# A new table of turns and of fillers for two interleaved sequences in a four-layer transformer kernel

## The diff under test

The four lists of turns are new throughout (they sum to the same 731, 586, 513 and 119 turns), the two strings of fillers are new, and GpSimd now waits for the small inputs ahead of this block in both sequences, where it did so for sequence 0 alone. The 20 fillers at the start of the program stay.

```diff
-TURNS = [[3, 2, 2, 1, 9, 6, 5, 4, 4, 2, 1, 2, 2, 2, 2, 7, 4, 2, 3, 7, 4, 2, 5, 2, 2, 1, 2, 4, 5, 2, 2, 3, 2, 2, 2, 2,
...
-          2, 1, 3, 2, 1, 1, 1, 3, 5, 8, 4, 2, 4, 6, 1, 8, 1, 8, 25, 5, 2],
...
-         [3, 2, 1, 2, 1, 1, 5, 5, 4, 5, 2, 2, 2, 4, 2, 4, 2, 4, 4, 5, 9, 3, 3, 11, 5, 3, 9, 2, 2, 2, 2, 2, 2, 2, 2]]
-
-HUMS = ['01111111110011111111010000010011010111111000',
-        '11000100011101111111011101100111100101111011']
+TURNS = [[1, 4, 3, 6, 6, 5, 2, 4, 1, 4, 1, 2, 1, 2, 2, 4, 8, 1, 2, 2, 4, 2, 2, 1, 1, 2, 1, 6, 2, 7, 1, 2, 1,
...
+          2, 1, 3, 1, 2, 3, 1, 1, 1, 4, 2, 35],
...
+         [1, 4, 3, 3, 3, 4, 4, 3, 4, 2, 2, 4, 2, 13, 2, 2, 15, 17, 6, 2, 6, 2, 5, 2, 2, 1, 5]]
+
+HUMS = ['11111111111111111111111111111111111111111111',
+        '11111111111111111111111111011111111111111111']
...
         def constants_pool(pool, name, z):
+            if name == "L0_attn_ff":
+                pool.wait_ge(small_in, 16 * SMALL)
             if name == "L0_attn_ff" and z.i == 0:
-                pool.wait_ge(small_in, 16 * SMALL)
```

## The program it belongs to

```python
# x: 16 sequences of 128 tokens x 128; ctx_1024: 77 keys per sequence; each core: NB = 2 sequences
x = x + _L0_attn_ref(_layernorm(x), ...)            # 16 heads, window; then a feed-forward with two norms
x = x + _L0_xattn_ref(_layernorm(x), ctx_1024, ...) # cross attention, mask
x = x + _L0_ffn_ref(_layernorm(x), ...)             # 8 experts, top 1, hidden 512
x = x + _L1_attn_ref(_layernorm(x), ...)            # attention with rotary positions
x = x + _L1_xattn_ref(_layernorm(x), ctx_1024, ...)
x = x + _L1_ffn_ref(_layernorm(x), ...)             # 3 blocks: linear, norm, gelu, linear
x = x + _L2_attn_ref(_layernorm(x), ...)            # sparse attention
x = x + _L2_xattn_ref(_layernorm(x), ctx_1024, ...) # 16 heads of 64
x = x + _L2_ffn_ref(_layernorm(x), ...)             # low rank
x = x + _L3_attn_ref(_layernorm(x), ...)            # linear attention
x = x + _L3_xattn_ref(ctx_1024, ctx_1024, _layernorm(x), ...)
x = x + _L3_ffn_ref(_layernorm(x), ...)             # 8 experts, top 2, hidden 256
```

## Baseline

| | |
|---|---|
| time, median of 3 runs | 342.19 us (341.81 to 342.24) |
| span of the profiled execution, slowest core | 340.5 us (cores 333.3 to 340.5) |
| TensorE matmuls busy | 293.5 us (86%), 1925 instructions |
| VectorE / ScalarE / GpSimd busy | 206.8 / 155.1 / 34.5 us |
| mean granted TensorE clock of that core | 0.862 |
| chain that ended last, by engine | PE 60%, DVE 20%, ACT 9%, issue 4%, DMA 3% |
| fillers in the program (ones in HUMS) | 28 + 29 = 57 of 88 |

### One profiled run, no edit

One profiled execution on the slowest core, in us unless ns is written; L12 is line 12 of the kernel. 1 busy time (PEld: TensorE's weight loads), 2 busy tenths in 40 slices (PEclk: granted clock), 3 DMA queues, 4 the chain that ended last, 5 costly groups with the idle time before them and its releaser, 6 DMA issues.

```text
span 340.5 us, 5471 instructions; the slowest of 8 cores (333.3 to 340.5 us)
## 1 busy us (share of the span) xinstructions
PE 293.5 (86%) x1925; PEld 206.7 (61%) x1925; DVE 206.8 (61%) x713; ACT 155.1 (46%) x447; POOL 34.5 (10%) x71
## 2 busy tenths in 40 slices
PE   8279878889999987998998987798899888978985
PEld 3036555569989983555663454446667674748874
DVE  2367569645776548865543348996368233547986
ACT  1036556633776850474753112744366543233331
POOL 1120140030000000000001111001024110000000
PEclk9859999956999998997895559996999975597998
DMA  6499980000000006300000000000000000000000
GB/s 147 157 329 333 312 309 7 2 0 0 2 2 2 2 0 231 142 1 0 2 2 1 0 0 1 2 0 2 0 2 2 2 0 0 0 2 0 3 0 15
DMA packets 4352, 17.14 MB, mean 50 GB/s; under 512 B 1123, under 2 KB 2019, under 8 KB 3558
## 3 DMA queue, kind: packets, MB, share of 16 engines
q1 hardware_dynamic: 4326, 16.81, 14.8%
HBM read 16.68 MB, written 0.13 MB: 49 GB/s over the span
## 4 chain that ended last, share of the span: by engine, by line
PE 60%; DVE 20%; ACT 9%; issue 4%; DMA 3%; POOL 2%; SPq 1%; DVEq 0%; ACTq 0%
PE ps L457 8%; PE ps L468 6%; PE ps L877 5%; PE ps L878 5%; PE ps L849 5%; PE ps L409 3%; DMA idx_i<-in_idx 3%; PE ps L477 3%; PE ps L414 3%; PE ps L1072 2%; DVE acc L1030 2%; PE ps L423 1%; DVE p L538 1%; DVE val L986 1%; PE ps L1286 1%
## 5 line engine op out<-in xcount | busy, mean ns | idle before, releaser
L392 POOL TENSOR_TENSOR rstd<-ve,neghalf 128x1 f32<-128x1 f32 x36 | 19.9, 552 | 253.5 <-DVE ve L388 253.5
L457 PE MATMUL ps<-masked 128*128 128x512 f32 (+1 forms) x80 | 40.1, 598 | 4.1 <-DVE masked L609 4.1
L877 PE MATMUL ps<-xnT,w_all 128*128 128x128 f32 x192 | 41.3, 299 | 1.3 <-DVE hT L989 1.3
L878 PE MATMUL ps<-xnT,w_all 128*128 128x128 f32 x192 | 40.0, 293 | 0.0
L849 PE MATMUL ps<-w_all,hT 128*128 128x128 f32 x192 | 33.4, 286 | 4.5 <-DVE acc L1030 4.3
L877 PEld LDWEIGHTS ps<-xnT,w_all 128*128 128x128 f32 x192 | 31.6, 207 | 3.0 <-DVE hT L989 1.8
L917 ACT ACTIVATE sg<-ps,gate_half 128x128 f32<-128x128 f32 x64 | 24.2, 378 | 18.2 <-PE ps L878 17.9
L878 PEld LDWEIGHTS ps<-xnT,w_all 128*128 128x128 f32 x192 | 31.9, 208 | 0.0
L534 DVE TENSOR_REDUCE smx<-ps 128x4 f32<-128x512 f32 (+1 forms) x40 | 24.0, 601 | 12.1 <-PE ps L457 6.5
L516 ACT COPY pT<-ps 128x512 f32<-128x512 f32 (+1 forms) x40 | 23.3, 584 | 17.5 <-PE ps L468 17.3
L468 PE MATMUL ps<-consts,p 128*128 128x128 f32 (+1 forms) x160 | 26.8, 295 | 5.1 <-ACT p L522 4.8
(11 more groups left out here) (285 smaller groups left out, 501.4 us busy)
## 6 DMA issues: line engine op xcount, KB each, us to landing
w_all<-in_w SPq DMA_DIRECT2D x4, 1536.0 KB, 17.9
w_all<-in_w SPq DMA_DIRECT2D x1, 3076.0 KB, 11.8
w_all<-in_w SPq DMA_DIRECT2D x1, 2048.0 KB, 32.7
w_all<-in_w SPq DMA_DIRECT2D x5, 256.0 KB, 23.8
w_all<-in_w SPq DMA_DIRECT2D x1, 768.0 KB, 28.7
w_all<-in_w SPq DMA_DIRECT2D x1, 512.0 KB, 5.8
w_all<-in_w SPq DMA_DIRECT2D x1, 400.0 KB, 27.4
wt<-in_qw SPq DMA_DIRECT2D x1, 384.0 KB, 21.9
```

The source lines that it names most:

```text
L457: ins = nc.tensor.matmul(dst, z.qz[:, t, :], z.kTx[:, :, 0:c.nk], start=True, stop=not c.window)
L877: nc.tensor.matmul(gate_ps, m.weights(j, "gate"), z.xnT, start=True, stop=True)
L878: nc.tensor.matmul(value_ps, m.weights(j, "value"), z.xnT, start=True, stop=True).then_inc(z.sem["f_psum"], 1)
```

## On the chip

Slower: a run takes 3.6% more time than it did.

| | before | after |
|---|---|---|
| time, median of 4 runs | 342.22 us (341.81 to 342.83) | 355.62 us (352.01 to 357.62) |
| after over before | | 1.0361, 95% interval 1.0308 to 1.0415 |
| span of the profiled execution, slowest core | 340.5 us | 355.8 us |
| mean granted clock of that core | 0.862 | 0.860 |
| TensorE busy, of that the fillers | 293.5, 27.8 us | 301.1, 40.8 us |

The kernel became 3.6% slower.

What follows compares the result with a forecast made beforehand. The prediction took TensorE, busy for 293.5 of 340.5 us, to set the end. Its terms, -8 us clock, -4 us overlap and +6 us fillers, gave -6 us, from 342.2 to 336 us, with a range of 324 to 349 us.

Steps and rivals of the forecast that it cites:

- The change does the same arithmetic: Whole kernel: same arithmetic, sequence 1 leading by about 30 of 366 turns, chains meeting dense matmuls; no size of its own.
- 8 us from the clock: Three slow stretches: matmuls at 2.4 GHz would save about 16 us; half expected, 8 us, because dependent norm chains remain.
- 4 us from covered waits: TensorE's waits for the normalized input (11.7 us) and second norm (2.0 us): the lead may cover 4 us.
- 6 us cost for 30 more fillers: Fillers on TensorE, 57 to 87: 12 to 18 us more, 6 us on the path, the rest in existing waits.
- The way to the other side: Dense stretches: clock unchanged, about 12 of the fillers' 15 us on path, 4 us overlap won, 350 us; chance of slower 0.30.

Runs made afterwards that it cites:

- the new order with one table: Changed kernel with both kinds of Gelu (14 activations) replaced by Tanh: ratio 0.9671 with the 87 new fillers, 0.9945 with the 57 old ones.

## Review

### Why the prediction was wrong

The prediction was 336 us, faster; the measured ratio to the kernel before is 1.0361 (1.0308 to 1.0415), 355.6 us in place of 342.2 us. All ratios below are to the kernel before.

**The main cause is the switching of ScalarE's function table.** The new order puts the Gelu feed-forward of one sequence beside the Exp attention of the other, and ScalarE loads a table 13 times in place of 5, at 1.28 us each. With the turns and fillers of the changed kernel kept, and only the six Gelu of the second layer replaced by Tanh, which needs no load beside Exp, the loads fell to 5 and the ratio to 0.9924 (0.9866 to 0.9983): 15.0 us for 8 loads. That is 1.9 us for each, half as much again as its duration. The Tanh itself is not what saves: in the kernel before, with 4 loads fewer by it, 5.8 us went, for 5.1 us of loads. The eight loads that went are those of the interleaved stretch; the kernel before had two in that stretch, and the change brought six more there and two elsewhere.

The Trainium skill has the rule for this: "ScalarE: Activation LUTs", section "Table sets: the hidden batching unit", tells to group activation calls by table set and not by function. The trace agrees, in that Tanh beside Exp brought no load and Gelu beside Exp did. The same page, section "What ACT_TABLE_LOAD costs", gives 1283 ns for the load, which is the duration of every one here. It adds a drain of about 1380 ns to each switch. The trace doesn't show that: where an activation, a load and the next activation follow each other on the chain that ended last, 0.02 us lie ahead of the load and 0.01 us behind it.

Step by step:

- *"The change does the same arithmetic", so only TensorE's row matters.* This is the step that failed and gave the wrong sign: the sum had no term for ScalarE and put it at nothing without a reason, and it measured about 15 us. The arithmetic is the same, the instructions are not: 8 more on ScalarE. With the number of loads held at 5, new order and new fillers together took 0.9924, 2.6 us less than before, where 6 us less were forecast. Overlap of a chain with the other sequence's dense work was counted as a gain only, where the two share an engine with a state. The profile before held the hint, single pieces of 1.28 us of ScalarE on the chain at 180, 212 and 286 us, each where the engine changed from one function to another.
- *8 us from the clock, because three slow stretches (70 to 80, 180 to 200 and 280 to 300 us) would run faster.* They did (0.50 to 1.00, 0.50 to 0.76 and 0.56 to 0.83), but the stretch from 40 to 60 us fell from 1.00 to about 0.57, the 10 us from 170 us on from 0.90 to 0.55 and those from 200 us on from 0.74 to 0.50. The mean clock of the slowest core stayed, 0.862 and 0.860, and so did that of the eight cores, 0.873 and 0.876. The gain was read only from the stretches that could improve.
- *4 us from covered waits.* None: TensorE's wait for the normalized input went from 11.7 to 13.4 us, that for the second norm from 2.0 to 1.9 us, that for the output of Exp from 4.8 to 6.9 us, that for the output of Gelu from 0.7 to 3.9 us.
- *6 us cost for 30 more fillers.* Wrong as a constant. Their busy time was sized well (12 to 18 us estimated, 13.0 us more measured), but what they cost or give depends on the rest. In the old order the new fillers alone made the kernel faster, ratio 0.9949 (0.9923 to 0.9974). In the new order without them it took 1.0249 (1.0190 to 1.0309) and with them 1.0361 (1.0308 to 1.0415), a cost of 1.1% that isn't clear of the noise, as the intervals touch. In the new order with one table it took 0.9945 without and 0.9671 with them, a gain of 2.7%. In all three pairs the added fillers raised the mean clock of the cores, by 0.02 to 0.04.
- *The way to the other side: fillers in dense stretches, 350 us.* Its time was nearer than the forecast, its mechanism wasn't the one: without the added fillers the kernel is still 2.5% slower than before.

The order itself, once the number of loads is equal, is worth nothing that these runs show: with 5 loads and the new fillers the new order stands at 0.9924 (0.9866 to 0.9983) and the old one at 0.9949 (0.9923 to 0.9974). With one load and the old fillers it may even be a loss of 1%: 0.9945 (0.9896 to 0.9993) against 0.9830 (0.9752 to 0.9908), intervals that just overlap. With one load and the new fillers only the new order was run (0.9671), so a gain by the order there is neither shown nor excluded.

How the 15.0 us divide can be read in part. In the stretch of the eight loads (from the low-rank weights of the second layer's feed-forward to the keys of the third layer's cross attention), with the same matmuls in both kernels, TensorE stood idle 4.5 us less without the loads and was busy 10.3 us less, at a clock of 0.89 in place of 0.81. So about two thirds of it is the longer busy time of the same matmuls. With the 57 old fillers the same stretch lost 4.9 us of idle time and only 5.4 us of busy time (clock 0.83 in place of 0.79). Over the whole program 12 loads cost 3.0% there (1.0249 against 0.9945), 0.9 us each, and 6.9%, about 2 us each, with the new fillers. So in this stretch the new fillers raise the price of the loads through the busy time, not through the idle time.

What stays open: no run held the clock while it took the loads away, so that the loads' gaps are what lowered it is likely and not shown. Why the clock gains more from the fillers when the loads are gone was not found either.

### What to carry to other kernels

When two independent chains are interleaved on one engine, look for state that the engine keeps between instructions; for ScalarE it is the function table. Put blocks with the same functions side by side, or pick functions of one table, before looking for overlap, and count the table loads of a new order before running it. A filler has no fixed price: measure it in the order in which it will stand.

### What the runs showed of the hardware that was not expected

- A table load on the path cost more than its 1.28 us: 1.9 us for each of eight in one stretch (15.0 us in all), of which 10.3 us were busy time of the same matmuls at a clock of 0.81 in place of 0.89. Twelve loads, in the same order but with 57 fillers in place of 87, cost 0.9 us each.
- Thirty more 128x512 fillers, 10 us of TensorE busy time (27.8 to 38.2 us), left the old order half a per cent faster. On the slowest core of either profile all other matmuls took 265.7 us before (293.5 less 27.8) and 254.6 us with them (292.8 less 38.2), while the mean clock of all cores over the runs was 0.873 and 0.898.
- The cores of one execution do the same program and differ: by 12.6 us, from 341.8 to 354.4 us, in one run of the changed kernel, the fastest at a clock of 0.90 and the slowest at 0.86. Since the slowest core is the time, such a difference on one core counts in full.
